# Graph layer with routed experts: row normalisation on ScalarE, first tokens turned by TensorE, half of the gated rows turned by VectorE

## The diff under test

The `z` tile has five buffers instead of three (the two further ones are `bias` and `wf2`, no longer needed there). ScalarE normalises the rows, with one more small operation for the negated mean times the root. The second-layer matmuls write their three components interleaved, so the residual is one VectorE operation instead of two. The first block's tokens are turned by four TensorE transposes instead of sixteen of VectorE; the first token numbers are read before the second set of picks is made. In each expert block the first half of `hid` is turned by sixteen VectorE transposes straight into `hidT`, instead of four TensorE transposes and a ScalarE copy. The node weights are scaled by VectorE in the front stage, and VectorE places one further half group of `aggT`. Several semaphores of the front stage are merged into one (not shown).

```diff
-ZB = 3
+ZB = 5
-        BY_ACT = 3
+        BY_ACT = 2
...
                         if u == KV_END:
                             diagonal()
+                            dve.wait_ge(load_w, 16 * 9)
+                            a, b = float(2 * P) ** -0.5, float(P) ** -0.5
+                            nc.vector.tensor_scalar(w1[:, 0, :], w1[:, 0, :], Y0 * a, None, ALU.mult)
...
+                            nc.vector.tensor_scalar(w2[:], w2[:], b, None, ALU.mult).then_inc(w_scaled, 1)
...
-                z = sbn("z", [P, ZB, D])
+                z = sbn("z", [P, ZB - 2, D])
+                z_at = [z[:, i, :] for i in range(ZB - 2)] + [bias[:], wf2[:]]
...
-                                ins = nc.tensor.matmul(bank[2 + c % 2][:CR, o * P:(o + 1) * P], lhs, w2[:, min(o, 1), :], start=True, stop=True)
+                                part_ = slice(0, P) if o == 0 else slice(P + o - 1, D, 3)
+                                ins = nc.tensor.matmul(bank[2 + c % 2][:CR, part_], lhs, w2[:, min(o, 1), :], start=True, stop=True)
...
+                            act.wait_ge(nroot, 2 * c + 1)
+                            nc.scalar.activation(mneg[:CR, c:c + 1], mneg[:CR, c:c + 1], ACT.Copy, scale=rstd[:CR, c:c + 1]).then_inc(nroot, 1)
+
+                        def normalise(c):
+                            act.wait_ge(nroot, 2 * c + 2)
+                            if c >= ZB:
+                                act.wait_ge(z_turn, c - ZB + 1)
+                                act.wait_ge(z_out[c % ZB], 16 * (c // ZB))
+                            nc.scalar.activation(z_at[c % ZB][:CR, :], xrow[:CR, c, :], ACT.Identity, scale=rstd[:CR, c:c + 1],
+                                                 bias=mneg[:CR, c:c + 1]).then_inc(z_done, 1)
...
-                            nc.vector.tensor_tensor(xs, xs, ps[:, 0:P], ALU.add)
-                            nc.vector.tensor_tensor(xv, xv, ps[:, P:D].rearrange("p (i d) -> p i d", i=3), ALU.add).then_inc(x2_done, 1)
+                            nc.vector.tensor_tensor(xrow[:CR, c, :], xrow[:CR, c, :], bank[2 + c % 2][:CR, :], ALU.add).then_inc(x2_done, 1)
...
+                            nc.vector.tensor_scalar(mneg[:CR, c:c + 1], mv[:CR, c, 0:1], -1.0, None, ALU.mult)
...
-                            turn_hidden(0)
                             hidden(UP[1], wup, 1)
-                            pe.wait_ge(hid_copied, b * 2 + 1)
+                            pe.wait_ge(first_turned, b + 1)
...
+                    pe.wait_ge(z_in, 16)
+                    for j in range(DJ):
+                        ins = nc.tensor.transpose(Y[:, j * BLK:(j + 1) * BLK], zb[:, j * P:(j + 1) * P], ident)
+                    ins.then_inc(turned, 1)
...
-                    picks(1)
-                    for n_ in range(2):
+
+                    def read_ids(n_):
...
-                    turn(16)
-                    copy_turned(2)
+                    read_ids(0)
+                    picks(1)
+                    read_ids(1)
+                    dve.wait_ge(turned, 2)
+                    nc.vector.tensor_copy(zT[:], Y[:].rearrange("p (j n) -> p j n", j=DJ)).then_inc(zt_done, 1)
...
+                            if h_ == 0:
+                                ins.then_inc(hid_first, 1)
+                                dve.wait_ge(hid_first, b + 1)
+                                for i in range(BLK // W):
+                                    for q in range(P // W):
+                                        ins = nc.vector.transpose(hidT[q * W:(q + 1) * W, 0:DJ, i * W:(i + 1) * W],
+                                                                  hid[i * W:(i + 1) * W, 0, :].rearrange("t (j p) -> t j p", j=DJ)[:, :, q * W:(q + 1) * W])
+                                ins.then_inc(first_turned, 1)
```

More of the change, by code:

```diff
@@ L178, in gps_layer @@
         routw = sb("routw", [P, DJ, EX])
-        passed, front_over, edges_over = sem("passed"), sem("front_over"), sem("edges_over")
+        passed, front_over, edges_over, w_scaled = sem("passed"), sem("front_over"), sem("edges_over"), sem("node_weights")
         routed = sem("routed")
@@ L263, in gps_layer @@
             aoT = vs[:].rearrange("p a g d -> p (a g d)")[:, 0:2 * DJ * CR].rearrange("p (a j n) -> p a j n", a=2, j=DJ)
-            member_s, cast_s, col_mm, counted, tile_mm, based, diag_s, row_mm = (sem(n_) for n_ in (
-                "member_done", "constants_cast", "counts_mm", "tiles_counted", "tile_starts_mm", "bases_done", "diagonals", "rows_mm"))
+            member_s, cast_s, once_mm, counted, based, diag_s = (sem(n_) for n_ in (
+                "member_done", "constants_cast", "single_mm", "tiles_counted", "bases_done", "diagonals"))
+            COUNTS, TILE_STARTS, ROWS, SORTED, TABLES = 1, 2, 3, 4, 5
             pos_mm, pos_read, placed_cols, zero_idx, zeros_made, zeroed = (sem(n_) for n_ in (
@@ L272, in gps_layer @@
                 "squares_done", "inverse_length", "factors_done"))
-            tabs_s, tabs_mm, tabs_done = sem("tables_found"), sem("tables_mm"), sem("tables_done")
-            ranked, sort_mm = sem("buckets_ranked"), sem("sorted_mm")
+            tabs_s, tabs_done = sem("tables_found"), sem("tables_done")
+            ranked = sem("buckets_ranked")
             quad_mm, eq_done, quad_ln, x_read, hot_done = (sem(n_) for n_ in (
@@ L557, in _ @@
                                                start=(b == 0), stop=(b == NB - 1))
-                    ins.then_inc(col_mm, 1)
+                    ins.then_inc(once_mm, 1)
                     pe.wait_ge(counted, 1)
-                    nc.tensor.matmul(bank[MM][:, 320:321], sconst[:, C_TRI2 - NKEEP:C_TRI2 - NKEEP + P], nt[:], start=True, stop=True).then_inc(tile_mm, 1)
+                    nc.tensor.matmul(bank[MM][:, 320:321], sconst[:, C_TRI2 - NKEEP:C_TRI2 - NKEEP + P], nt[:], start=True, stop=True).then_inc(once_mm, 1)
                     pe.wait_ge(diag_s, 1)
                     nc.tensor.matmul(bank[MM][:, 328:328 + 3 * NB], const[:P // 2, C_ONE:C_ONE + P], diag[:].rearrange("p a b -> p (a b)"),
-                                     start=True, stop=True).then_inc(row_mm, 1)
+                                     start=True, stop=True).then_inc(once_mm, 1)
                     turn_edges(0)
@@ L578, in _ @@
                             nc.tensor.matmul(bank[MM][:, 0:3 * NB], const[:P // 2, C_ONE:C_ONE + P], sorted_[:].rearrange("p a b -> p (a b)"),
-                                             start=True, stop=True).then_inc(sort_mm, 1)
+                                             start=True, stop=True).then_inc(once_mm, 1)
                         if u == TABS_AT:
@@ L586, in _ @@
                                     ins = nc.tensor.matmul(TAB[k][0:1, j * P:(j + 1) * P], tb[:, k, j:j + 1], ident, start=True, stop=True)
-                            ins.then_inc(tabs_mm, 1)
+                            ins.then_inc(once_mm, 1)
                         if u in TURN_AT:
@@ L791, in tables @@
                     def tables():
-                        dve.wait_ge(sort_mm, 1)
+                        dve.wait_ge(once_mm, SORTED)
                         link(nc.vector.tensor_copy(nrow[:].rearrange("p a b -> p (a b)"), bank[MM][:, 0:3 * NB]))
@@ L915, in _ @@
                     dve.wait_ge(load_c, 16 * 2)
-                    dve.wait_ge(col_mm, 1)
+                    dve.wait_ge(once_mm, COUNTS)
                     col = bank[MM][:, 0:EK]
@@ L921, in _ @@
                     nc.vector.tensor_copy(nt[:], cnt_i[:]).then_inc(counted, 1)
-                    dve.wait_ge(tile_mm, 1)
+                    dve.wait_ge(once_mm, TILE_STARTS)
                     link(nc.vector.tensor_scalar(off[:], bank[MM][:, 320:321], float(P), float(P), ALU.mult, ALU.add))
@@ L931, in _ @@
                     nc.vector.tensor_copy(base[:], base_i[:]).then_inc(based, 1)
-                    dve.wait_ge(row_mm, 1)
+                    dve.wait_ge(once_mm, ROWS)
                     er_ = bank[MM][:, 328 + 2 * NB:328 + 3 * NB].unsqueeze(1).to_broadcast([P, ZI, NB])
@@ L993, in _ @@
                         if u == TABS_AT:
-                            dve.wait_ge(tabs_mm, 1)
+                            dve.wait_ge(once_mm, TABLES)
                             for j in range(TS):
@@ L1004, in _ @@
                             diagonal()
+                            dve.wait_ge(load_w, 16 * 9)
+                            a, b = float(2 * P) ** -0.5, float(P) ** -0.5
+                            nc.vector.tensor_scalar(w1[:, 0, :], w1[:, 0, :], Y0 * a, None, ALU.mult)
+                            nc.vector.tensor_scalar(w1[:, 1, :], w1[:, 1, :], a / float(np.sqrt(3.0)), None, ALU.mult)
+                            nc.vector.tensor_scalar(w1[:, 2, :], w1[:, 2, :], a, None, ALU.mult)
+                            nc.vector.tensor_scalar(w1[:, 3, :], w1[:, 3, :], Y0 * a, None, ALU.mult)
+                            nc.vector.tensor_scalar(w2[:], w2[:], b, None, ALU.mult).then_inc(w_scaled, 1)
                         if u in Q_AT:
```

(36 more changed lines are left out.)

## The program it belongs to

```python
S = shifted_softplus(agg[:, :256] @ W1_s) @ W2_s          # node stage, scales left out
V = (agg[:, 256:1024] by W1_v) by W2_v                    # three components
x2 = x_mix + concat([S, V.reshape(n, 384)])               # V as (channel, component)
z = (x2 - mean(x2)) / sqrt(var(x2) + eps)                 # row by row
logits = z @ router_w.T; top-2 of 8 experts, softmax over the two
y = silu(z @ w_gate) * (z @ w_up) @ w_down                # of each chosen expert
out = x2 + sum of the two weighted y
```

## Baseline

| | |
|---|---|
| median of 3 runs | 1580.67 us (1580.18 to 1587.14) |
| profiled execution | 1579.48 us, span 1577.8 us |
| TensorE busy | 1401.8 us (89%) |
| VectorE busy | 915.8 us (58%) |
| ScalarE busy | 638.9 us (40%) |
| GpSimd busy | 757.0 us (48%) |
| chain that ended last | PE 64%, POOL 21%, issue 7%, DVE 3%, DMA 3% |
| matmuls L1706 (gate, up) | 960, 299.7 us |
| matmuls L1718 (down) | 480, 152.7 us |
| VectorE transposes L1785 | 352, 106.4 us, mean 302 ns |

### Its profile

How to read it: one execution, slowest core, us unless ns; L and a number is a source line. 1 busy time by engine, 2 the same in 40 slices (tenths; PEclk the granted TensorE clock), 3 DMA queues, 4 the chain that set the end, 5 groups by cost and what they waited for, 6 DMA issues and landing times.

```text
span 1577.8 us, 24763 instructions
## 1 busy us (share of the span) xinstructions
PE 1401.8 (89%) x6831; PEld 659.2 (42%) x6832; DVE 915.8 (58%) x2194; ACT 638.9 (40%) x1124; POOL 757.0 (48%) x776
## 2 busy tenths in 40 slices
PE   6566998867769999999999999782999999999997
PEld 4243444334324444444444444462433334433333
DVE  8745665568737777777777777665332233322332
ACT  2354555545426665666656666540111111111111
POOL 3777777777766655666556665102511111111111
PEclk8677999979879999999999999895999999999999
DMA  4875333333268888888888888852123542514512
GB/s 149 321 256 162 112 113 116 115 113 111 102 219 256 248 247 247 251 250 247 247 249 250 250 247 222 262 217 70 21 81 126 186 156 57 180 41 166 187 25 85
DMA packets 130351, 274.52 MB, mean 174 GB/s; under 512 B 21129, under 2 KB 67933, under 8 KB 129346
## 3 DMA queue, kind: packets, MB, share of 16 engines
q0 software_dynamic: 49872, 150.16, 31.8%
q1 hardware_dynamic: 80434, 123.84, 23.5%
HBM read 211.55 MB, written 64.99 MB: 175 GB/s over the span
## 4 chain that ended last, share of the span: by engine, by line
PE 64%; POOL 21%; issue 7%; DVE 3%; DMA 3%; ACT 0%; SPq 0%; DVEq 0%; POOLq 0%; ACTq 0%
POOL edge_list L423 20%; PE psum L1190 19%; PE psum L1706 17%; PE psum L1718 9%; PE psum L1203 7%; PE psum L1198 5%; PE psum L1185 2%; PE psum L1713 1%; POOL slot_list L1638 1%; DMA shared<-node_table,shared 1%; PE psum L1368 1%; DMA z_rows<-z 1%; PE psum L1369 1%; DVE zN L1785 1%; PE psum L1293 1%
## 5 line engine op out<-in xcount | busy, mean ns | idle before, releaser
L1094 POOL DMA_INDIRECT shared<-node_table,shared x343 | 324.3, 945 | 222.3 <-DVE msg L1162 131.2
L423 POOL DMA_INDIRECT edge_list<-rec,place x313 | 316.8, 1012 | 99.6 <-issue 95.1
L1164 DVE TENSOR_TENSOR msg<-shared,psum 128x768 f32<-128x768 f32 x339 | 321.0, 947 | 0.0
L1190 PE MATMUL psum<-wf,hT 128*128 128x512 f32 x678 | 316.0, 609 | 2.0 <-ACT psum L1124 2.0
L1706 PE MATMUL psum<-shared,zT 128*64 128x512 f32 (+1 forms) x960 | 299.7, 598 | 9.6 <-DVE zT L1779 9.4
L1124 ACT COPY psum<-bias 128x512 f32<-128x512 f32 x343 | 202.1, 590 | 227.8 <-DVE msg L1164 209.1
L1162 DVE TENSOR_TENSOR msg<-shared,psum 128x256 f32<-128x256 f32 x339 | 140.7, 415 | 145.5 <-PE psum L1190 142.0
L1190 PEld LDWEIGHTS psum<-wf,hT 128*128 128x128 f32 x678 | 122.8, 191 | 160.0 <-issue 139.7
L1706 PEld LDWEIGHTS psum<-shared,zT 128*64 128x64 f32 (+1 forms) x960 | 112.6, 159 | 179.0 <-issue 169.4
L440 PE MATMUL psum<-wf,fT 128*128 128x512 f32 (+1 forms) x158 | 100.8, 725 | 80.6 <-DVE rec L767 77.2
L1718 PE MATMUL psum<-shared,hidT 128*64 128x512 f32 (+1 forms) x480 | 152.7, 597 | 0.0
(11 more groups left out here) (304 smaller groups left out, 1531.6 us busy)
## 6 DMA issues: line engine op xcount, KB each, us to landing
shared<-edge_list SPq DMA_DIRECT2D x356, 130.0 KB
shared<-in_L_ffn_w_gate SPq DMA_DIRECT2D x8, 2048.0 KB, 8.9
shared<-in_L_ffn_w_up SPq DMA_DIRECT2D x8, 2048.0 KB, 14.2
shared<-in_L_ffn_w_down SPq DMA_DIRECT2D x8, 2048.0 KB, 19.7
shared<-node_table,shared POOLq DMA_INDIRECT x343, 3.8
edge_list<-rec,place POOLq DMA_INDIRECT x313, 2.6
raw<-in_records SPq DMA_DIRECT2D x19, 256.0 KB, 3.5
xrow<-in_x SPq DMA_DIRECT2D x10, 250.0 KB
```

What stands on the lines that cost most here:

```text
L423: nc.gpsimd.indirect_dma_start(out=edge_list, out_offset=bass.IndirectOffsetOnAxis(ap=place[:n_, c:c + 1].bitcast(U32), axis=0), in_=rec[: ...
L1094: nc.gpsimd.indirect_dma_start(out=gat[:, k % G, :], out_offset=None, in_=table, in_offset=bass.IndirectOffsetOnAxis(ap=ix, axis=0)).then_ ...
L1164: nc.vector.tensor_tensor(m[:, 1:7, :].rearrange("p (a i) f -> p a i f", a=2), g[:, P:D].rearrange("p (i f) -> p i f", i=3).unsqueeze(1).t ...
L1190: nc.tensor.matmul(WP[k % TS][:], hT[:, (k // TS) % 2, (k % TS) * P:(k % TS + 1) * P], wf2[:], start=False, stop=True, skip_group_check=Tr ...
```

## Timing with the edit

Faster: a run takes 1.1% less time than it did.

The changed kernel took 1564.41 us (median of 4 runs, 1563.2 to 1568.18) against 1581.56 us for the kernel before (4 runs, 1580.18 to 1587.14): ratio 0.9886, 95% interval 0.9866 to 0.9907. That is 17.2 us less. The profiled execution took 1563.2 us.

What follows compares the result with a forecast made beforehand. TensorE bounds the expert blocks; a chain of normalisation, routing and gathers bounds the stretch from node stage to second block. Gains 10 + 9.5 - 1, about 18 us, give 1562 us, range 1554 to 1571.

Steps and rivals of the forecast that it cites:

- The gain at the start: Node stage to the second expert block: shorter chain of normalisation, routing and gathers, nearly 10 us gained.
- Steady blocks: Expert blocks: removing four TensorE transposes saves the matmul stream 0.43 to 0.58 us each, 9 to 10 us over 19 blocks.
- The replacement fits into a wait with 0.8 us to spare: Steady block: VectorE's sixteen transposes (5.04 us) end near 1319.1, before the down matmuls would start near 1319.9.
- The way in which the change could have lost: Expert blocks: transposes half as slow again (7.5 us), TensorE waits 1.7 us in 19 blocks, 1594 us; slower 0.04.
- Waits of `z` tiles for their buffers: Node stage: with five buffers tile 9 waits for tile 4's store, already in; about 7 us of waiting goes.
- The first gather capped by the last store of `z`: After the node stage: first gather needs tile 9's store, landing near 1085; about 8 us earlier.
- Reading them earlier: Routing: reading the first ids before the second picks gives some 1.7 us more.
- The second gather 10.8 us earlier: Start of the experts: TensorE turns the first tokens in about 0.6 us, so it follows GpSimd's queue, near 1093.3.
- About 1 us lost by scaling the weights earlier and by the interleaved writes to PSUM: Front stage and second-layer matmuls: earlier weight scaling on VectorE and stride-3 PSUM writes cost about 1 us.
- The second block: Its first down matmul, before at 1144.95: nearly 10 us earlier, after 0.9 us net for the hidden transposes.
- The normalisation itself only changes engine: Node stage: moving row normalisation to another engine was given no gain of its own.

## Review

### Why the prediction was right

The prediction was 1562 us (1554 to 1571); measured were 1564.41 us against 1581.56 us. The main cause is two gains that add up, and the prediction had both. In the expert blocks, where TensorE runs without a break, four transposes leave its stream: 10.0 us over the last 19 of 21 blocks, 0.53 us a block on average. On the way from the node stage to the third expert block, a chain of normalisation, routing and gathers gets shorter: 6.2 us net in the traces. With only the first half of `hid` turned by VectorE instead of TensorE the kernel took 1577.32 us against 1582.71 us; with all the rest of the change and that part left out it took 1571.83 us. That is 5.4 and 10.9 us less, 16.3 us together against 17.2 us of the whole. The 95% intervals of the two run from 3.6 to 9.0 us and from 6.8 to 15.5 us, so that they add up is shown by the traces more sharply than by the times.

Two sizes inside the sum were off. The gain at the start was put at 10 us, of which 2.7 us were lost again to TensorE's clock, and the steady gain came out at its forecast size partly by luck. Point by point:

- **Steady blocks, 9 to 10 us predicted, 10.0 us measured.** The forecast took the four transposes out at 0.43 to 0.58 us for each of 19 blocks. A block whose tokens belong to one expert lost about 0.45 us, but one with tokens of two experts 0.74 us: before, its gate and up with the transposes took 10.30 + 0.59 + 3.58 us of the chain, after 13.73 us. Ten blocks of one and nine of two make 11.2 us. Some 1.1 us of it was lost again, most of it where the shorter block made TensorE wait 0.8 us for a down weight. Neither was foreseen, and the two errors partly cancel.
- **The replacement fits into a wait with 0.8 us to spare.** It fits: VectorE's sixteen transposes take 5.04 us and end 0.91 us before the first down matmul. The room is smaller than that, since the weight load ahead of the matmul reads their result and starts 0.48 us after they end. The Trainium skill, "VectorE: DVE Perf Modes", section "The three transpose paths", lists TensorE's transpose as one that goes to PSUM and VectorE's as one that goes to SBUF in 32x32 blocks only; that fits here, since VectorE's result needs no copy by ScalarE. By itself VectorE's way is the slower one here: 5.04 us for what TensorE did in 0.60 us, with a copy of 0.58 us by ScalarE behind it. What counts is which engine has the idle time.
- **The way in which the change could have lost: the new transposes take half as long again beside GpSimd's descriptor work, and the kernel ends at 1594 us.** It did not happen: the mean of the 336 new ones is 303 ns, that of the token transposes before was 302 ns. Sixteen of them took 5.05 us in a stretch of 5 us in which GpSimd was busy for 2.11 us.
- **Waits of `z` tiles for their buffers, 7 us predicted.** In the changed kernel this is right, and it is the buffers: with three of them instead of five it took 1571.23 us, 6.8 us more, its tiles waited 9.0 us in all for stores, and its routing started 7.3 us later. Moving only the normalisation to ScalarE changed nothing (1581.73 us against 1582.16 us).
- **The first gather capped by the last store of `z`, near 1085, so 8 us earlier.** Measured 7.87 us; the trace names the store as its releaser. The first token numbers were ready at 1085.1, so the cap costs little. Reading them earlier was put at 1.7 us; with three buffers, where they still release the gather, it came 1.46 us sooner after the start of the routing. Behind the node stage, with almost nothing else moving, the stores flow at 128 GB/s with a DMA share of 0.33, and two stores of 250 KB for each tile then take 4.0 us, the spacing that the prediction used. The Trainium skill, "DMA: Bandwidth & Descriptors", section "Why a DMA increments its semaphore by 16 and not by 1", says that such a transfer uses the largest number of engines up to 16 that divides the size of its outer dimension, which is taken here to be its rows. By it 125 rows get 5 of 16 engines, a share of 0.31 by estimate; the trace's 0.33 is close to it.
- **The second gather 10.8 us earlier, since it no longer waits for VectorE's transposes of the first tokens.** Measured 9.93 us, and 11.0 us counted from the first matmul of the node stage, which came 1.07 us later in this execution. The gather does follow GpSimd's own queue, as forecast. With the first tokens turned by VectorE again the kernel took 1567.89 us, 3.5 us more, and the second gather came 2.95 us later after the first. TensorE's four transposes took 1.09 us at a granted clock of 0.50 and not the 0.6 us that were forecast; nothing waited for that.
- **About 1 us lost by scaling the weights earlier and by the interleaved writes to PSUM.** This is not shown. The node stage started 1.07 us later, but its start varies by more than that between executions (1021.7 to 1024.9 us without the earlier scaling), and no run has the one without the other.
- **The second block, nearly 10 us predicted at its first down matmul and kept from there on.** This term was mis-sized. The matmul came 8.88 us earlier. That its sixteen transposes, less the four transposes and eight up matmuls that no longer stand there, would cost 0.9 us net was right (1.0 us). But from there 2.7 us went: TensorE had waited 5.23 us for the transposes, its granted clock fell from 1.00 to 0.50, and six records took 5.26 us instead of 2.58. Only 6.20 us were left at the third block. The prediction took the matmuls' durations as fixed; they kept them behind a wait of 2.26 us in the kernel before and not behind one of 5.23 us. The Trainium skill, "TensorE: Matmul & The Clock Gate", section "Part 1: The HAM clock gate", says that "the default state is throttled, and activity releases the throttle"; the trace agrees, with 0.50 after the wait of 5.23 us.
- **"The normalisation itself only changes engine".** True of the time by itself, not of what goes with it. With VectorE normalising, TensorE was busy for only 1.61 of 4 us at the first tiles of the kernel before, where the clock held. With five buffers but the normalisation left on VectorE it was 1.63 of 4 us, and behind it the clock fell to 0.50 in the profiled execution: the routing then started 55.0 us after the stage's first matmul, no earlier than before (55.1 us). With ScalarE normalising, TensorE was busy for 3.10 to 3.54 of 4 us in that stretch and the clock held in all five profiles. Five buffers without the move took 1576.9 us, with runs from 1573.06 to 1580.79 us. How often the clock falls there was not measured, so how much of the 17.2 us the move protects stays open.

### What to carry to other kernels

When one engine runs without a break, look for work that another can take over inside a wait that exists, and work out the slack of that wait from the trace of one block: here 5.04 us of transposes fitted with 0.48 us left. Count the slack up to the first instruction that reads the result: here that was the weight load, 0.43 us ahead of its matmul. When work moves to another engine, ask where the first engine will now wait longer than before, and what its clock does behind that wait: here TensorE waited 5.23 us at one place instead of 2.26 us, and 2.7 us were given back. A buffer that waits for its store is found in the releaser of the idle time, and more buffers help only up to the next thing that needs the same stores. When a loop gets faster, look at what feeds it: here the loads of the weights began to come late.

### What the runs showed of the hardware

- TensorE's granted clock after one wait in the second expert block: a wait of 2.26 us left it at 1.00 (the kernel before); after 3.41 us eight records took 5.05 instead of 3.60 us; after 4.72, 5.19, 5.23 and 5.62 us six records took 4.54, 5.49, 5.26 and 5.46 us instead of 2.74.
- A gap of the same size did not always cost the clock: in the node stage, with TensorE busy for 1.61 of 4 us it stayed at 1.00 in one execution, with 1.63 of 4 us it fell to 0.50 in another.
- ScalarE took 0.81 us to normalise a 125x512 tile, VectorE 0.54 us. It did not matter for the time: moving the normalisation alone took 1581.73 us against 1582.16 us.
- With shorter blocks the weights can come late. In the steady blocks of the changed kernel TensorE waited once, 0.8 us at 1467.67, for a 2 MB down weight that had taken 20.48 us to land, about the length of a block (21.3 us). All four profiles with the first half of `hid` turned by VectorE show such waits (0.8, 0.8, 1.1 and 1.4 us in all), none of the four with TensorE's transposes does. So loading the weights looks like the next limit of these blocks; no run tested that.
